# A graph layer's query table in one float32 copy, with the split into two parts made at each visit

**Profiler page.** One profiled execution on the slowest core, in us unless ns is written; L12 is line 12 of the kernel. 1 busy time (PEld: TensorE's weight loads), 2 busy tenths in 40 slices (PEclk: granted clock), 3 DMA queues, 4 the chain that ended last, 5 costly groups with the idle time before them and its releaser, 6 DMA issues. The chain is left out here.

```text
span 3577.4 us, 49546 instructions
## 1 busy us (share of the span) xinstructions
PE 2624.7 (73%) x12159; PEld 2158.2 (60%) x12159; DVE 2174.7 (61%) x6206; ACT 1955.4 (55%) x4098; POOL 1702.2 (48%) x1791
## 2 busy tenths in 40 slices
PE   6597776777777777777777777777777777777776
PEld 5244655666656566666666666666665666666665
DVE  3674655566666566566666666666656665666657
ACT  4364555555555555555555555555555555555554
POOL 1662444544444454454544445445454544545433
PEclk9798888888888888888888888888888888888888
DMA  6685565656656565665656656566565656656644
GB/s 196 144 246 189 174 184 166 182 175 188 181 175 180 175 189 174 185 182 176 188 174 184 180 178 186 174 186 184 174 189 168 189 176 181 186 175 187 179 143 144
DMA packets 314376, 642.57 MB, mean 180 GB/s; under 512 B 77068, under 2 KB 134784, under 8 KB 314344
## 3 DMA queue, kind: packets, MB, share of 16 engines
q0 software_dynamic: 130624, 425.12, 41.3%
q1 hardware_dynamic: 182728, 214.31, 19.3%
q10 hardware_dynamic: 992, 2.79, 0.2%
HBM read 583.38 MB, written 58.64 MB: 179 GB/s over the span
## 5 line engine op out<-in xcount | busy, mean ns | idle before, releaser
L951 POOL DMA_INDIRECT e_kv<-kv_tab,e_idx x1568 | 1527.0, 974 | 1611.0 <-DMA e_idx<-src_tiles_dram 1182.9
L1000 PE MATMUL e_gate_ps<-wd_hi_lo,high 128*128 128x512 f32 x1572 | 845.9, 538 | 750.6 <-DVE e_gated L1140 744.5
L1068 ACT ACTIVATE e_gate_ps<-e_gate_ps 128x1024 f32<-128x1024 f32 x786 | 793.3, 1009 | 1053.6 <-DMA q_tab<-l_q_out 511.2
L1150 DVE CUSTOM_DVE_ANT_0 e_gated<-e_gated,e_q_ps 128x256 f32<-128x256 f32 x1576 | 594.8, 413 | 1182.2 <-remote 989.3
L1140 DVE TENSOR_TENSOR e_gated<-e_kv,e_gate_ps 128x1024 f32<-128x1024 f32 x788 | 956.1, 1213 | 33.9 <-issue 15.5
L988 PE MATMUL e_sum_ps<-e_gated,weighed_hot 128*128 128x256 f32 x3168 | 892.1, 407 | 18.5 <-issue 16.3
L1000 PEld LDWEIGHTS e_gate_ps<-wd_hi_lo,high 128*128 128x128 f32 x1572 | 353.0, 225 | 841.8 <-DVE e_gated L1140 775.3
L1001 PE MATMUL e_gate_ps<-wd_bias,low 128*128 128x512 f32 x1572 | 711.4, 453 | 0.0
L988 PEld LDWEIGHTS e_sum_ps<-e_gated,weighed_hot 128*128 128x128 f32 x3168 | 632.7, 211 | 111.1 <-issue 17.1
L1084 ACT ACTIVATE weighed_hot<-hot,e_attn 128x128 f32<-128x128 bf16 x1580 | 516.3, 400 | 47.4 <-DVE e_attn L1160 47.4
L1019 PE MATMUL e_q_ps<-q_win,hot_t 128*128 128x256 f32 x1572 | 513.0, 344 | 6.0 <-issue 6.0
(11 more groups left out here) (162 smaller groups left out, 1502.7 us busy)
## 6 DMA issues: line engine op xcount, KB each, us to landing
e_attr<-attr_groups_dram SPq DMA_DIRECT2D x784, 128.0 KB
e_kv<-kv_tab,e_idx POOLq DMA_INDIRECT x1568
e_q_next<-q_tab SPq DMA_DIRECT2D x98, 256.0 KB
sum_tab<-e_sums SPq DMA_DIRECT2D x100, 128.0 KB
e_prior<-sum_tab SPq DMA_DIRECT2D x99, 128.0 KB
kv_tab<-l_kv_out SPq DMA_DIRECT2D x49, 256.0 KB
q_tab<-l_q_out SPq DMA_DIRECT2D x49, 256.0 KB
xt_tab<-xt_out SPq DMA_DIRECT2D x49, 132.0 KB, 1.7
```

The lines of the kernel that those rows point to most:

```text
L951: pool.indirect_dma_start(kv[:, k, :], None, kv_tab, bass.IndirectOffsetOnAxis(ap=idx[:, k:k + 1], axis=0)).then_inc(kv_landed[k // G][k % ...
L1000: nc.tensor.matmul(gate_ps[:, k, :], high[:, s % 2, cols], wd_hi_lo[:], start=True, stop=False)
L1068: nc.scalar.activation(gate_ps[:, 2 * p:2 * p + 2, :], gate_ps[:, 2 * p:2 * p + 2, :], ACT.Silu).then_inc(silu_ready[s][p], 1)
L1150: last = nc.vector.tensor_tensor_reduce(rows, rows, q_ps[:, k, :], 1.0, 0.0, ALU.mult, ALU.add, dot[:, s * G + k:s * G + k + 1])
```

**Old kernel.**

| what | value |
|---|---|
| time, median of 3 runs | 3578.03 us (3571.56 to 3580.03) |
| profiled execution | 3579.18 us, its span 3577.4 us |
| TensorE matmul busy | 2624.7 us (73%) |
| VectorE busy | 2174.7 us (61%) |
| ScalarE busy | 1955.4 us (55%) |
| GpSimd busy | 1702.2 us (48%) |
| mean granted TensorE clock | 0.828 of full speed |
| DMA moved | 642.57 MB, 180 GB/s |

**Task.**

```python
q = x_norm @ Wq.T + bq;  k = x_norm @ Wk.T + bk;  v = x_norm @ Wv.T + bv
dk = silu(edge_attr @ Wdk.T + bdk);  dv = silu(edge_attr @ Wdv.T + bdv)
attn = jnp.sum(q[dst] * k[src] * dk, axis=1)
attn = silu(attn) * cosine_cutoff(edge_weight)
msg = v[src] * dv * attn[:, None]
agg = segment_sum(msg, dst, num_segments=N)
x = layernorm(x + x + agg @ Wo.T + bo)
```

**Modification.** The table of queries in HBM goes from 512 columns (rounded part beside rest) to 256 (float32). The two instructions per tile that split the queries in the first layer are taken out. In each visit ScalarE writes the rounded half of `q_win` and VectorE the rest, in group 1 between `dot_rows(1, 0)` and `gate_rows(1, 1)`.

```diff
-    q_tab = nc.dram_tensor("q_tab", (NP, 2 * H), F32, kind="Internal").ap()
+    q_tab = nc.dram_tensor("q_tab", (NP, H), F32, kind="Internal").ap()
...
-        q_out = sb("q_out", [P, OUT, 2 * H], F32R)
...
-                    sp.wait_ge(q_low, t + 1)
-                    sp.dma_start(q_tab[rows(t), :], q_out[:, t % OUT, :].bitcast(F32)).then_inc(q_stored[t % OUT], 16)
+                    sp.wait_ge(q_biased, t + 1)
+                    sp.dma_start(q_tab[rows(t), :], q_full[:, t % OUT, :]).then_inc(q_stored[t % OUT], 16)
...
-                def round_q(t):
-                    act.wait_ge(q_biased, t + 1)
-                    if t >= OUT:
-                        act.wait_ge(q_stored[t % OUT], 16 * (t // OUT))
-                    nc.scalar.copy(q_out[:, t % OUT, 0:H], q_full[:, t % OUT, :]).then_inc(q_high, 1)
...
-                            dve.wait_ge(q_low, t - OUT + 1)
+                            dve.wait_ge(q_stored[t % OUT], 16 * (t // OUT))
...
-                def low_q(t):
-                    if 0 <= t < TILES:
-                        dve.wait_ge(q_high, t + 1)
-                        nc.vector.tensor_tensor(q_out[:, t % OUT, H:2 * H], q_full[:, t % OUT, :], q_out[:, t % OUT, 0:H], ALU.subtract).then_inc(q_low, 1)
...
-        q_next = sb("q_next", [P, 2 * H], F32)
+        q_next = sb("q_next", [P, H], F32)
...
-                    nc.scalar.copy(q_win[:], q_next[:]).then_inc(q_ready, 1)
+                    nc.scalar.copy(q_win[:, 0:H], q_next[:]).then_inc(q_high, 1)
...
+                def low_window():
+
+                    dve.wait_ge(q_high, visit.cur)
+                    nc.vector.tensor_tensor(q_win[:, H:2 * H], q_next[:], q_win[:, 0:H], ALU.subtract).then_inc(q_ready, 1)
...
                             else:
                                 one_hot(c)
                                 dot_rows(c, 0)
+                            if c == 1:
+                                low_window()
                             gate_rows(c, 1)
                             attend(c)
                             low_attr(c)
```

More of the change, by code:

```diff
@@ L458, in layer0 @@
                              "rstd_ready", "shift_ready"))
-        turned, turned_copied, q_done, q_biased, kv_done, q_high, q_low, kv_copied = (
-            sem(n) for n in ("turned", "turned_copied", "q_done", "q_biased", "kv_done", "q_high", "q_low", "kv_copied"))
+        turned, turned_copied, q_done, q_biased, kv_done, kv_copied = (
+            sem(n) for n in ("turned", "turned_copied", "q_done", "q_biased", "kv_done", "kv_copied"))
         q_stored, kv_stored = sems("q_stored", OUT), sems("kv_stored", OUT)
@@ L504, in _ @@
                     sp.dma_start(kv_tab[rows(t), :], kv_out[:, t % OUT, :]).then_inc(kv_stored[t % OUT], 16)
-                    sp.wait_ge(q_low, t + 1)
-                    sp.dma_start(q_tab[rows(t), :], q_out[:, t % OUT, :].bitcast(F32)).then_inc(q_stored[t % OUT], 16)
+                    sp.wait_ge(q_biased, t + 1)
+                    sp.dma_start(q_tab[rows(t), :], q_full[:, t % OUT, :]).then_inc(q_stored[t % OUT], 16)
                     sp.dma_start(sum_tab[rows(t), :], zeros[:]).then_inc(sums_zeroed, 16)
                 last = slice(TILES * P, (TILES + 1) * P)
-                for table, part in ((sum_tab, slice(0, H)), (q_tab, slice(0, H)), (q_tab, slice(H, 2 * H))):
-                    sp.dma_start(table[last, part], zeros[:]).then_inc(sums_zeroed, 16)
+                for table in (sum_tab, q_tab):
+                    sp.dma_start(table[last, :], zeros[:]).then_inc(sums_zeroed, 16)
                 for s in range(OUT):
@@ L513, in _ @@
                     sp.wait_ge(kv_stored[s], 16 * len(range(s, TILES, OUT)))
-                sp.wait_ge(sums_zeroed, 16 * (TILES + 3))
+                sp.wait_ge(sums_zeroed, 16 * (TILES + 2))
             @block.tensor
@@ L573, in evacuate @@
                         copy_kv(t - 2)
-                    if 0 <= t - 3 < TILES:
-                        round_q(t - 3)
                 def probabilities(g):
@@ L619, in _ @@
                             evacuate(t)
-                for t in range(TILES, TILES + 3):
+                for t in range(TILES, TILES + 2):
                     evacuate(t)
@@ L640, in queries @@
                         add_bias(t - 2)
-                        low_q(t - 4)
                 def scores(g):
@@ L772, in _ @@
                 queries(late)
-                queries(range(TILES, TILES + 4))
+                queries(range(TILES, TILES + 2))
 class Visits:
@@ L847, in edge_stage @@
         attr_landed, idx_landed, q_landed = sems("attr_landed", GROUPS), sems("idx_landed", 2), sem("q_landed")
-        q_ready = sem("q_ready")
+        q_high, q_ready = sem("q_high"), sem("q_ready")
         kv_landed = [sems(f"kv_landed{i}_", 2) for i in range(GROUPS)]
@@ L1049, in _ @@
                 preset(act, silu_dot_ready, 3)
-                act.sem_inc(q_ready, 2)
+                act.sem_inc(q_high, 2)
                 for p in range(2):
@@ L1127, in _ @@
                 dve.sem_inc(cut_ready, 2)
+                dve.sem_inc(q_ready, 2)
                 nc.vector.memset(sums[:], 0.0).then_inc(sums_ready, 1)
```

**Forecast.** The prediction took the edge stage's 98 visits as a loop of engines waiting for each other, no engine full. 3578 + 108 - 8 = 3678 us, lowered for swallowed delay to 3670 us; range 3610 to 3695 us.

**Effect.** Run time went up by 4.7%.

The changed kernel takes 3742.37 us (median of 8 runs, 3736.25 to 3747.56) against 3574.11 us before, measured beside it: a ratio of 1.0466, 95% interval 1.0452 to 1.0481, or 168 us more. The forecast was 3670 us, with 3695 us as the upper bound.

What follows compares the result with a forecast made beforehand.

Steps and rivals of the forecast that it cites:

- the side: Whole kernel: slower 0.85, within 0.3% 0.08, faster by over 0.3% 0.07.
- the place of the new step: Edge stage, before gating of group 1's second pair: worst place, since gate products, attention weights and index load follow that gating.
- the loop passes the delay on in full: Edge stage: nothing seen that takes up the gating's 1.1 us delay per visit.
- The 8 us that the prediction took off: Idle time ahead of the next dot products swallows a little delay: 3678 lowered to 3670 us.
- the way to the other side: Long wait ahead of next dot products swallows all 1.1 us, ending near 3565 us; faster by over 0.3% given 0.07.
- the size of the wait: Edge stage: copy starts at 1821.90, ends near 1822.31; gating after the subtraction near 1822.8 instead of 1821.69, 1.1 us later.
- the 8 us of the first layer: First layer: removed rounding (19.9 us) and subtraction (22.0 us) give back an estimated 8 us of 42, engines having idle time.
- the 108 us forecast for both: Edge stage: copy wait and subtraction delay the gating 1.1 us in each of 98 visits, 108 us.
- The subtraction was sized at 0.45 us: Edge stage, VectorE: the added 128x256 subtraction per visit takes about 0.45 us.
- the halved loads of queries give nothing: Smaller query loads save no time, since no wait for the queries shows.

**Why the prediction had the side right and the size wrong.**

The main cause of the 168 us: in each of the 98 visits VectorE's gating of the second pair in group 1 starts 1.78 us later, because ahead of it VectorE now waits 1.35 us for ScalarE's rounded copy of the queries and then subtracts for 0.35 us, and nothing in the loop takes the delay up. The visit grew by 1.72 us, from 32.09 to 33.81 us.

- That the place of the new step, between the dot products and the gating that TensorE and the next index load wait for, is the critical one was right. Left out together (so that the queries' rest stays zero), wait and subtraction gave back the whole loss (ratio to the kernel before 0.9994, 0.9968 to 1.0019); moved one instruction later on VectorE, behind the gating, they cost 0.3% (1.0002 to 1.006). The Trainium skill, page "PSUM — Partial Sum Buffer", section "Engine vs sequencer instructions", calls the queues of ScalarE and VectorE strict FIFO; this trace agrees, since the gating, whose own inputs were there, started only 0.35 us after the subtraction that waited.
- That the loop passes the delay on in full was right. The stretch from the gating to the next visit took 20.58 us before and 20.55 us after, and VectorE's long wait ahead of its dot products stayed at 989.3 and 985.6 us. That wait ends with GpSimd's gathers or up to 2.3 us behind them (187 of 192 times before), and the gathers of the second half of a visit start 3.88 us after this gating in the kernel before and 3.84 us in the changed one: its end moves with the gating. The 8 us that the prediction took off for delay that this wait might swallow were not there, and the way to the other side that it named, a wait whose cause doesn't move, an absorbed delay and 3565 us, did not happen.
- The step that failed is the size of the wait. The prediction put the delay at 1.1 us a visit: it read from one visit that ScalarE's copy starts 0.21 us after the gating (1821.90 against 1821.69) and took it for all 98. That makes 0.62 us of wait with the copy's 0.41 (1822.31 - 1821.69); the changed kernel waits 1.35 us on average. Over all visits of the kernel before the copy starts 0.97 us after the gating. The SiLU ahead of it starts together with VectorE's dot products in 44 visits, about 0.68 us after them in 11, about 1.4 us in 37 and later still in 6. The visit that was read was one of the 44. For such visits the sum holds: in the changed kernel the gating starts 0.99 us later than before in the 35 in which both still start together, but 1.67 us later in the 18 with the SiLU about 0.68 us behind, and 2.35 us later in the 40 with it about 1.38 us behind. Which of these groups the visit came from was chance. With the average in the prediction's own sum the delay is 0.97 + 0.40 (ScalarE's copy, now half as wide) + 0.35 (the subtraction) and a few hundredths from engine to engine, 1.75 us; 98 x 1.75 = 172 us, and less the 8 us of the first layer the forecast would have been 3578 + 172 - 8 = 3742 us. With the wait kept and the subtraction left out the kernel took 3705.07 us, by its ratio of 1.042 some 150 us over the kernel before (142 us between the medians); that wait alone is larger than the 108 us forecast for both.
- The subtraction was sized at 0.45 us; it costs 0.34. Alone at that place, fed so that it needn't wait for ScalarE, it cost 33 us by the ratio (1.0092, 1.0062 to 1.0123), 30 us between the medians; 98 x 0.34 is 33 us. The trace of the changed kernel gives it 0.42 us, but the gating behind it starts 0.35 us after its start. The Trainium skill, page "Perfetto Trace Analysis", section "Optimizing Scalar/DVE Operations", says that an instruction's fixed overhead for data access shows longer in a profile than it keeps the engine busy, since the part for the write acknowledgement overlaps the next instruction; the 0.42 and 0.35 us agree with that.
- That the first layer gives back about 8 us is borne out by the trace: the first visit of the edge stage begins at 320.1 us instead of 328.4. In the time of the whole kernel it was not resolved: without wait and subtraction the kernel was 0.06% under the kernel before, with an interval that holds both 9 us of gain and none.
- That the halved loads of queries give nothing was in line with what was seen: 19.4 MB less were moved, and the kernel without wait and subtraction was not measurably faster.

The lower granted clock (0.814 against 0.828) is no cause of its own that the traces show: the stretches before the dot products and behind the gating, which hold 40% and 60% of TensorE's work, were not longer (10.81 and 10.78 us, 20.58 and 20.55 us).

**What to carry to other kernels.**

Where a new step on one engine waits for another engine, its price is set by how the two run against each other, and that offset may differ from one turn of a loop to the next: read it over all turns, or at least over enough to see its spread, before it is multiplied by the count. A wait in front of the instruction that releases the others was paid in full here in every turn; the same step one instruction later, behind that release, was nearly free, so look for the first place behind it that is still early enough for the one who needs the result.

**What the runs showed of the hardware that was not expected.**

In a steady loop with the same instructions in every turn the offset between ScalarE's SiLU and VectorE's dot products was not spread evenly: it was within 0.1 us in 44 of 98 visits of the kernel before, and mostly near 0.68 or 1.38 us in the others; after the change it was 35, 18 and 40 visits for these three. In nearly all visits the steps are on VectorE's side. Taken from the end of GpSimd's last gather of a run of eight, the SiLU starts 1.3 to 1.95 us later in 93 of the 98 visits, whereas the dot products start 1.67, 0.85 or 0.12 us later (medians of the 44, 11 and 37 visits). VectorE's wait ahead of these dot products, some 4.5 us, so ends with the gathers or shortly behind them; its end the profile names only "remote". All six kernels have such waits, twice in a visit, with totals between 965 and 997 us. What makes VectorE start at one of three distances behind the gathers, and ScalarE nearly always at one, was not tried.
